# Graph convolutions with the adjacency product first and the weights second

## What was changed

In both convolutions the adjacency multiplies the unweighted features, and the weights follow: `adj @ (h @ W + b)` becomes `(adj @ h) @ W + rowsum(adj) * b`. The first convolution reads the normalised features in the layout that they have (tokens on partitions), split by `norm_split`; its transposed result is copied by ScalarE, and `linear0` turns it back. The second one's result is multiplied by the weights in two matmuls of 512 columns (`linear1`), whose output has the LSTM's layout; relu and split are fused in `relu_split`. The row sums come from a second load of the adjacency by rows (4 MB), summed by ScalarE and VectorE. The first period is written separately, some of its loads are in another order, and the aggregate of `back` moves from k = 0 to 3 to k = 6 to 8.

```diff
@@ vector @@
+            def relu_split(source, hi, lo, hi_set, value, done):
+                dve.tensor_scalar(hi, source, 0.0, None, ALU.max).then_inc(hi_set, 1)
+                dve.wait_ge(hi_set, value)
+                dve.scalar_tensor_tensor(out=lo, in0=source, scalar=0.0, in1=hi.bitcast(F32), op0=ALU.max,
+                                         op1=ALU.subtract).then_inc(done, 1)
...
+            def norm_split(g):
+                dve.wait_ge(ln_done, g.count(1, 2))
+                wait_past(dve, conv0_done, g.count(NC, 0))
+                relu_split(norm[:, :, :], n_hi[:, :, :], n_lo[:, :, :], n_hi_set, g.count(1, 2), n_lo_set)
...
+            def source(g, c):
+                dve.wait_ge(linear0_done, g.count(NC, c + 1))
...
+                sums = half(feat, c).rearrange("p (n d) -> p n d", d=P)
+                for i in range(TPC):
+                    n = c * TPC + i
+                    ins = dve.scalar_tensor_tensor(out=sums[:, i, :], in0=bg0_row[:, :], scalar=rowsum[:, n:n + 1],
+                                                   in1=small[c][:, i * P:(i + 1) * P], op0=ALU.mult, op1=ALU.add)
...
+                relu_split(sums, tiles_of(y_hi, c), tiles_of(y_lo, c), y_hi_set, g.count(NC, c + 1), y_lo_set)
...
+            def last_source(g, c):
+                dve.wait_ge(linear1_done, g.count(NC, c + 1))
...
+                for (piece, columns, n), (rows, _columns, _n) in zip(run_pieces(h2, c), run_pieces(row_runs, c)):
+                    ins = dve.scalar_tensor_tensor(out=piece, in0=rows, scalar=bg1_column[:, 0:1],
+                                                   in1=by_runs(small[c], columns, n), op0=ALU.mult, op1=ALU.add)
...
+                        if k == 13:
+                            last_source(front, 1)
+                            first_split(front)
@@ tensor @@
-            def norm_transposed(g):
...
-            def row_sums(c, tiles):
...
+            def linear1(g, c):
...
+                pe.matmul(small[c][:, :], wg[:, 1, :], feat[:, c * CH:(c + 1) * CH], start=True,
+                          stop=True).then_inc(linear1_done, 1)
...
+                first_convolution(y_hi, y_lo, y_hi_set, y_lo_set, conv1_done, FIRST_TILES)
+                pe.wait_ge(rows_spread, 1)
+                for c in range(NC):
+                    pe.matmul(gate_ps[c][:, :], ones[:, :], spread[:, c * CH:(c + 1) * CH], start=True,
+                              stop=True).then_inc(rows_ps, 1)
...
                     if k == 0:
 
-                        if back is not None:
+                        if front is not None:
+                            convolution_hi(front, 0, 0)
+                        elif back is not None:
                             normalised_hi(back, 0, ended)
-                        if second:
-                            row_sums(0, ALL_TILES)
-                        if third:
-                            spread_inverse_roots(0)
-                        if front is not None:
-                            norm_transposed(front)
                     if lstm is not None:
                         step(lstm, k)
...
+                        if k == 12:
+                            convolution_lo(front, 1, 1)
+                            linear1(front, 0)
+                        if k == 13:
+                            linear1(front, 1)
@@ sync @@
+            for n in range(NT):
+                if n >= FIRST_ROWS:
+                    sp.wait_ge(rows_summed, n - FIRST_ROWS + 1)
+                sp.dma_start(rows_stage[n], adj_rows[n * P:(n + 1) * P, :]).then_inc(rows_in[n], 16)
```

More of the change, by code:

```diff
@@ L250, in program, with run_pieces, by_runs, hid_bank @@
         in_order = state[:, :].rearrange("p (a r) -> p r a", r=RUNS)
-        def hid_bank(n, front):
-            return (small + small if front is None else acc + [small[0], gate_ps[FORGET]])[n]
+        def run_pieces(buffer, c):
+            by_run = buffer[:, :].rearrange("p (r a) -> p r a", a=RUN)
+            t, end = c * CH, (c + 1) * CH
+            while t < end:
+                a, first = divmod(t, RUNS)
+                n = min(RUNS - first, end - t)
+                rows = (end - t) // RUNS if n == RUNS else 1
+                yield by_run[:, first:first + n, a:a + rows], slice(t - c * CH, t - c * CH + rows * n), n
+                t += rows * n
+        def by_runs(half, columns, n):
+            return half[:, columns].rearrange("p (a r) -> p r a", r=n)
+        def hid_bank(n):
+            return small[n % 2]
         def is_last(g):
@@ L275, in program @@
         adj_in = [sem(f"adj_in{n}") for n in range(NT)]
+        rows_in = [sem(f"rows_in{n}") for n in range(NT)]
+        rows_summed, rows_reduced = sem("rows_summed"), sem("rows_reduced")
+        rows_spread, rows_ps, rows_set = sem("rows_spread"), sem("rows_ps"), sem("rows_set")
+        blocks_masked = sem("blocks_masked")
         first_consts_in = sem("first_consts_in")
@@ L485, in half @@
                 return buffer[:, c * CH:(c + 1) * CH]
[L487 to L509, removed]
@@ L511, in hidden, with convolution_copied @@
-            def hidden(g, n, front):
+            def convolution_copied(g, which, c):
+                if which == 0:
+                    act.wait_ge(conv0_done, g.count(NC, c + 1))
+                    wait_past(act, linear1_done, g.count(NC, c + 1 - NC))
+                    act.activation(half(feat, c), acc[c][:, :], ACT.Identity).then_inc(conv0_copied, 1)
+                else:
+                    act.wait_ge(conv1_done, g.count(NC, c + 1))
+                    act.wait_ge(y_lo_set, g.count(NC, c + 1))
+                    act.activation(half(feat, c), acc[c][:, :], ACT.Identity).then_inc(conv1_copied, 1)
@@ new lines, in first_period @@
+            def first_period():
+                sum_rows(ROWS_BY_ACT[0:3])
+                convolution_copied(Graph(0), 0, 0)
+                convolution_copied(Graph(0), 0, 1)
+                sum_rows(ROWS_BY_ACT[3:])
+                act.wait_ge(wih_in, 16 * NW)
+                for hi, _lo, staged, _source in weight_parts:
+                    act.activation(hi, staged, ACT.Identity).then_inc(w_hi_ready, 1)
+                for c in range(NC):
+                    act.wait_ge(rows_ps, c + 1)
+                    for piece, columns, n in run_pieces(row_runs, c):
+                        ins = act.activation(piece, by_runs(gate_ps[c], columns, n), ACT.Identity)
+                    ins.then_inc(rows_set, 1)
+                convolution_copied(Graph(0), 1, 0)
+                convolution_copied(Graph(0), 1, 1)
@@ L527, in stage @@
                     if front is not None:
[L528 to L538, removed]
@@ L550, in stage @@
-                    if back is not None and k in ((8, 9) if front is None else (9, 10)):
-                        first = 2 * (k - (8 if front is None else 9))
-                        hidden(back, first, front)
-                        hidden(back, first + 1, front)
+                        if k in (2, 4):
+                            convolution_copied(front, 0, k // 2 - 1)
+                        if k == 11:
+                            convolution_copied(front, 1, 0)
+                    if back is not None and k in ((8, 9) if front is None else (9, 11)):
+                        first = 0 if k == (8 if front is None else 9) else 2
+                        hidden(back, first)
+                        hidden(back, first + 1)
@@ L554, in stage @@
                 if ended is not None and lstm is None:
-                    hidden(late, 0, front)
-                    hidden(late, 1, front)
-                    hidden(late, 2, front)
-                    hidden(late, 3, front)
                     for n in range(4):
-                        hidden(ended, n, front)
+                        hidden(late, n)
+                    for n in range(4):
+                        hidden(ended, n)
             periods(act, stage)
@@ new lines, in first_period @@
+            def first_period():
+                first_norm(0)
+                first_norm(1)
+                for n in range(1, NT):
+                    split_adjacency(n)
+                for nth, n in enumerate(ROWS_BY_DVE):
+                    dve.wait_ge(rows_in[n], 16)
+                    dve.tensor_reduce(rowsum[:, n:n + 1], rows_stage[n].unsqueeze(1), AX, ALU.add).then_inc(rows_reduced, 1)
+                source(Graph(0), 0)
+                source(Graph(0), 1)
+                rows_by_run()
@@ new lines, in first_period @@
+                ln_moments_of(Graph(1), 0)
+                split_weight(0)
+                dve.wait_ge(consts_in, 16 * (CONSTS - FIRST_CONSTS))
+                split(w1_stage, w1_hi[:, :], w1_lo[:, :], w1_hi_set, 1, w1_split)
+                dve.tensor_tensor(bias[:, :], bias_in[:, 0, :], bias_in[:, 1, :], ALU.add).then_inc(consts_made, 1)
+                norm_split(Graph(1))
+                dve.wait_ge(rows_set, NC)
+                last_source(Graph(0), 0)
```

(178 more changed lines are left out.)

446 lines of the change are left out of this document (221 added, 225 removed).

## The program it belongs to

```python
# x [8, 1024, 128], adj [1024, 1024]
h = jnp.maximum(_layernorm(x), 0.0)
h = relu(einsum('ts,bsh->bth', adj, h @ Wg0 + bg0))      # first graph convolution
h = relu(einsum('ts,bsh->bth', adj, h @ Wg1 + bg1))      # second graph convolution
for p in range(1, 5):                                    # four LSTMs over windows of p time steps
    wins = h[:, :nw * p, :].reshape(B * nw, p, H)
    last = _lstm_last(Wih[p - 1], Whh[p - 1], bih[p - 1], bhh[p - 1], wins)
    h = h.at[:, arange(nw) * p + (p - 1), :].set(last)
x = x + h
h = jnp.maximum(_layernorm(x), 0.0)
A_norm = adj + eye                                       # deg = column sums + row sums - diagonal
A_hat = A_norm * dinv[:, None] * dinv[None, :]           # dinv = rsqrt(deg)
out = batchnorm(relu(batchnorm((A_hat @ h) @ W1.T + b1)) @ W2.T + b2)
return x + out
```

## Where the time went without the edit

| | before |
|---|---|
| median time of 3 runs | 717.3 us |
| the profiled execution's own time | 716.83 us |
| its span in the trace | 715.0 us |
| mean granted TensorE clock | 0.985 |
| PE busy | 673.1 us (94%) |
| PEld busy | 586.7 us (82%) |
| DVE busy | 509.8 us (71%) |
| ACT busy | 335.2 us (47%) |
| POOL busy | 80.6 us (11%) |
| HBM read, written | 15.03 MB, 8.39 MB |

### Its profile

One profiled execution on the slowest core, in us unless ns is written; L12 is line 12 of the kernel. 1 busy time (PEld: TensorE's weight loads), 2 busy tenths in 40 slices (PEclk: granted clock), 3 DMA queues, 4 the chain that ended last, 5 costly groups with the idle time before them and its releaser, 6 DMA issues.

```text
span 715.0 us, 11719 instructions
## 1 busy us (share of the span) xinstructions
PE 673.1 (94%) x3860; PEld 586.7 (82%) x3860; DVE 509.8 (71%) x1241; ACT 335.2 (47%) x715; POOL 80.6 (11%) x64
## 2 busy tenths in 40 slices
PE   7989999799999999999999999999999999999975
PEld 7768888788898889988999799888988988988434
DVE  6767675777478767876677767866687568687675
ACT  5336345434544444534544454444544464532925
POOL 1030021022102030113002300202010002010000
PEclk8999999899999999999999999999999999999997
DMA  8730000000000100000000100010000000002308
GB/s 314 219 74 1 1 1 1 0 1 1 1 0 1 60 1 1 1 30 32 0 0 0 59 0 0 0 59 0 1 2 1 1 1 1 1 1 90 145 1 235
DMA packets 25562, 23.95 MB, mean 33 GB/s; under 512 B 2225, under 2 KB 19505, under 8 KB 25521
## 3 DMA queue, kind: packets, MB, share of 16 engines
q1 hardware_dynamic: 23360, 22.81, 9.7%
q10 hardware_dynamic: 2160, 0.61, 0.4%
HBM read 15.03 MB, written 8.39 MB: 33 GB/s over the span
## 4 chain that ended last, share of the span: by engine, by line
issue 47%; PE 33%; DVE 11%; POOL 4%; ACT 3%; DMA 1%; SPq 0%; POOLq 0%; DVEq 0%; ACTq 0%
PE bank L909 5%; PE bank L911 5%; PE bank L910 5%; PE bank L971 5%; PE bank L972 4%; PE bank L986 4%; PE bank L937 2%; POOL norm L347 2%; POOL rstd L408 2%; DMA xa<-adj_t_dram 1%; PE bank L964 1%; ACT cell_tanh L482 1%; DVE rec L693 1%; DVE cell L682 1%; ACT gate L477 1%
## 5 line engine op out<-in xcount | busy, mean ns | idle before, releaser
L477 ACT ACTIVATE gate<-bank,bias 128x258 f32<-128x258 f32 (+1 forms) x392 | 171.4, 504 | 205.1 <-PE bank L911 204.5
L909 PE MATMUL bank<-state_hi,wih_hi 128*128 128x258 f32 (+1 forms) x392 | 122.3, 312 | 8.8 <-DVE state_lo L590 5.8
L911 PE MATMUL bank<-state_hi,wih_lo 128*128 128x258 f32 (+1 forms) x392 | 118.4, 302 | 0.0
L910 PE MATMUL bank<-state_lo,wih_hi 128*128 128x258 f32 (+1 forms) x392 | 118.4, 302 | 0.0
L971 PE MATMUL bank<-adj_hi,y_hi 128*128 128x512 f32 x256 | 102.2, 399 | 0.4 <-DVE y_hi L588 0.4
L972 PE MATMUL bank<-adj_lo,y_hi 128*128 128x512 f32 x256 | 101.6, 397 | 0.0
L693 DVE TENSOR_TENSOR rec<-gate,cell_tanh 128x258 f32<-128x258 f32 (+1 forms) x104 | 56.2, 540 | 55.7 <-ACT cell_tanh L482 55.7
L909 PEld LDWEIGHTS bank<-state_hi,wih_hi 128*128 128x128 f32 x392 | 74.5, 190 | 14.1 <-DVE state_lo L590 6.7
L482 ACT ACTIVATE cell_tanh<-cell 128x258 f32<-128x258 f32 (+1 forms) x112 | 50.6, 452 | 74.5 <-DVE cell L682 54.4
L910 PEld LDWEIGHTS bank<-state_lo,wih_hi 128*128 128x128 f32 x392 | 74.9, 191 | 2.9 <-issue 0.2
L911 PEld LDWEIGHTS bank<-state_hi,wih_lo 128*128 128x128 f32 x392 | 74.7, 190 | 0.0
(11 more groups left out here) (157 smaller groups left out, 1223.7 us busy)
## 6 DMA issues: line engine op xcount, KB each, us to landing
hidden_scratch<-hb SPq DMA_DIRECT2D x16, 256.0 KB, 2.0
hidden<-hidden_scratch SPq DMA_DIRECT2D x4, 1024.0 KB, 9.1
out_dram<-xa SPq DMA_DIRECT2D x16, 256.0 KB, 3.1
xa<-adj_t_dram SPq DMA_DIRECT2D x7, 512.0 KB, 8.9
xa<-x_dram SPq DMA_DIRECT2D x7, 512.0 KB, 7.2
xa<-x_dram SPq DMA_DIRECT2D x2, 256.0 KB, 3.7
h<-adj_t_dram SPq DMA_DIRECT2D x1, 512.0 KB, 11.0
whh_first_stage<-whh_t_dram SPq DMA_DIRECT2D x2, 256.0 KB, 11.2
```

The source lines that it names most:

```text
L477: act.activation(gate[:, q, st.own], gate_ps[q][:, 0:n], ACT.Tanh if q == CELL else ACT.Sigmoid, bias=bias[:, (st.p - 1) * GATES + q:(st.p ...
L909: pe.matmul(bank, a_hi, b_hi, start=first, stop=False)
L910: pe.matmul(bank, a_hi, b_lo, start=False, stop=False)
L911: return pe.matmul(bank, a_lo, b_hi, start=False, stop=last)
```

## A guess before measuring

It took TensorE to bound the steady periods: 717.3 us, less 14 (transposes 8.3, second linear layer 1.5, row sums 4), plus 3.5 for the period's end, gives about 707. It predicted 706.5 us, range 699 to 714.

## Measured

Run time went up by 2.8%.

The kernel became slower. Median 736.38 us (735.8 to 738.04, 4 runs) against 716.12 us (714.76 to 717.96, 4 runs) for the kernel before beside it: a ratio of 1.0276, 95% interval 1.0254 to 1.0297.

A forecast was written before the change was run, and what follows sets the result against it.

The forecast's parts named there:

- TensorE is the bound in the steady periods: Steady periods: in 90 us TensorE is busy 88.0 us, VectorE 64.7 and ScalarE 42.7, so TensorE sets the time.
- what leaves TensorE's list leaves the time: Steady periods: work taken off TensorE should shorten the run, by 14 us in sum.
- the transposes: TensorE, per graph: eight transposes of 1.04 us together go, 8.3 us for eight graphs.
- the second linear layer: TensorE, per graph: 2 matmuls instead of 8 over 1,024 columns, 0.2 us less each, 1.5 us in all.
- The period's end: End of a period: VectorE's state, bias and split have less TensorE work as cover, costing 0.5 us in seven periods, 3.5 us.
- The prediction's way to a slower kernel: Period-end wait of 2.5 us in seven periods and first step 5 us late: about 726 us; slower had chance 0.07.
- The first period: Start of the kernel: convolution starts earlier, but 4 MB more stands ahead of the weights; counted even, within 3 us.
- The row sums: TensorE: 32 matmuls, 7.6 us, go and two of at most 2.1 us return; of 5.5 us, 4 counted as gain.

## Review

### Why the prediction was wrong

**The main cause.** The change did not lose by its arithmetic or its extra load, but by where VectorE's other work came to stand in the periods. Three blocks stood ahead of LSTM operations on whose result TensorE waits: scaling and split of the second normalisation ahead of step 10 (its result is wanted at step 11), moments ahead of step 6, and hidden-layer statistics, with the new split of the next graph's features behind them, ahead of the last step. With the scaling and split, the moments and the statistics moved and everything else of the change kept, the kernel took 709.8 us instead of 736.4: 12.5, 8.2 and 5.8 us, 26.6 in all, more than the whole loss of 20.3. In the four steady periods (the fourth to the seventh, with a graph in every stage) TensorE's idle time was 1.4 us each before, 5.7 us after the change and 1.1 us with the three moves. How much of the 26.6 us the same moves would give the kernel before was not tried, and neither was the new order of TensorE's own list by itself; so the three amounts are what each move gave, and not shares of the loss.

**The step that failed** is the one from "TensorE is the bound in the steady periods" to "what leaves TensorE's list leaves the time". The prediction read VectorE's 64.7 us busy in 90 us as slack. It is slack on average only. VectorE works in order, and the LSTM's chain runs through it at each of 14 steps, so what counts is which block stands between one state and the next cell. The diff moved the moments from k = 6 to 5 and the scaling and split from k = 7 to 9, behind a scaled aggregate, and put a new split of 1.9 us behind the statistics at k = 12. The prediction has no price for any of the three. What was shown instead, in every steady period: 2.10 to 2.50 us of standing for the split of a recurrent state at step 11 with a lower clock behind it, 1.06 to 1.34 us for a state's split at step 7, and 1.27 to 1.36 us at the period's end. The longest waits of a steady period in the kernel before were 0.85 and 0.60 us. Moving only the scaling and split to k = 9 in the kernel before cost 6.6 us (723.4 us), with nothing of the change in it.

**What left TensorE** was sized well in sum, by two terms that missed in opposite directions. In a steady period the transposes took 0.79 us by the distance of starts (1.04 was assumed), and the second linear layer fell from 1.62 to 0.96 us, 0.66 us where 0.2 was assumed; 1.45 us together against 1.24. With the three moves the steady period is 75.38 us against 76.96, 1.6 us shorter, of which 1.2 us is TensorE's work and the rest its waits: the gain is real and appears once the waits are gone. 709.8 us lies in the range that was given, for a kernel that was not the one predicted.

**The period's end** was named as the place that gets tighter, at 0.5 us for each of seven periods. It stood for 1.27 to 1.36 us in four of them (5.3 us in all), and the LSTM's first matmul behind it was late by 1.5 us by the distance of starts. So the right wait was named, at about a third of its size. Its ground was a misreading: the 5.8 us in which TensorE had waited for `state_lo` before the change were four waits of 0.65 to 1.92 us (at 63.0, 119.8, 132.6 and 587.4 us of the trace), none of them in a steady period and only the one of 0.65 us at a period's end. The prediction's way to a slower kernel (the same wait at 2.5 us, and a first step 5 us late) had the direction for a reason that did not occur: the biggest wait was in the middle of the period, and the first step was early.

**The first period** was counted as even within 3 us, with 4 MB more ahead of the weights. The first LSTM step came 2.4 us earlier (48.12 against 50.48 us), and the transposes of the first finished state, at the start of the third period, 4.4 us earlier. So the second load of the adjacency did not make the start longer.

**The row sums** were counted as 4 us gained. Their 32 matmuls all stood ahead of the transposes of the first finished state, and the 4.4 us gained up to there hold them together with everything else that changed in the first two periods. The third period grew by 0.5 us, and its two longest waits, both for a state's split, were 5.65 and 2.63 us, where those of the kernel before were 1.92 and 1.46. The row sums were not tried alone.

**The lower clock** was no term of the prediction. In the kernel after it came behind the wait at step 11 and cost about 1.6 us there: with the scaling and split moved away from k = 9 no wait is left at that step, and the granted clock is 1.00 through the same steps, where it was 0.51 for 3 us.

### What to carry to other kernels

Where a recurrent chain passes through an engine that works in order, its mean load says nothing of slack: go through its list step by step and add up what stands between one link of the chain and the next, before and after the change. When a rewrite frees the busiest engine and comes out slower, compare the wait table by the producer it names, then move the blocks ahead of that producer, one at a time; the arithmetic may be right. And count what follows a gap too: here 2.24 us of standing brought about 1.6 us more in slow matmuls.

### What the runs showed of the hardware

In these traces a VectorE operation that starts while a large GpSimd operation is under way ends just behind it. The product of gate and tanh takes 0.43 us in its other steps; started at 411.98 us, with GpSimd's 1.90 us operation under way since 411.50, it ended at 413.69. The kernel before has this too, in places where less depends on it (a product of 1.74 us where 0.52 is usual). With all three blocks moved the meeting is still there: a cast of a state took 1.88 us, where 0.29 to 0.30 is usual, and TensorE waited 0.24 us behind it. The Trainium skill, page "SBUF — State Buffer", section "SBUF: two separate sides", says that the two engines share a pair of ports under an exclusive lock: between a GpSimd operation that reads SBUF and a VectorE operation with two inputs in SBUF, as this product has, whoever starts first holds it for its whole operation and the other is blocked. The trace agrees: the 1.71 us end 0.3 us behind GpSimd's operation. So moving a block on VectorE also moves the GpSimd operation that it releases, and with it the place of the collision.

After 2.24 us without a matmul TensorE ran at 1.00 for a moment and then at 0.51 until about 418.5 us, its 512-column matmuls 0.43 us apart instead of 0.23. Behind the waits of 1.34 and 1.36 us in the same period the matmuls kept the pace of the upper level. The length of the wait alone does not tell: in the second period of the kernel with only the scaling and split moved a wait of 2.40 us for a recurrent state's split was followed by 3 us at 0.60, and with all three moved the same wait, 2.35 us, by 3 us at 1.00.

An fp32 product of 512 columns against stationary weights took 0.23 us for each of its two records, so the linear layer cost 0.96 us in two matmuls, and 1.62 us in eight matmuls of 128 columns over the same 1,024 columns.
